# Regrouping the projection, convolution and step-size work inside the chunks of a two-layer selective-scan kernel

## The chip, the cores and the metric

The kernel runs on one NeuronCore of a Trainium2 chip. The figure is device time in microseconds (us): before the change the median of three runs is 2723.3 us (2721.56 to 2725.22). A profile is one execution by itself; its times are read within that execution.

The engines are TensorE (PE for its matmuls, PEld for its weight loads), VectorE (DVE), ScalarE (ACT), GpSimd (POOL) and SyncE (SP, which issues DMAs). Each works through its own instructions in order and waits on semaphores that the others raise.

## The reference, cut to what matters

Input is one sequence x of 4096 tokens by 256. Two layers follow, each of them:

```python
x = x + _block(_rmsnorm(x, norm_w[i]), ...)

xz = einsum('bld,ed->ble', x, in_w)            # 256 -> 1024
xb, z = split(xz, 2)                           # 512 each
xb = silu(causal_conv4(xb, cw) + cb)           # 4 taps, per channel
dbc = einsum('ble,re->blr', xb, xp_w)          # 512 -> 16 + 16 + 16
delta, Bm, Cm = ...                            # the three parts of dbc
delta = softplus(einsum('blr,er->ble', delta, dtw) + dtb)
dA = exp(delta[..., None] * -exp(a_log))       # 512 channels x 16 states
mi = delta[..., None] * Bm[:, :, None, :] * xb[..., None]
# per token:  v = 0.6 * v + mi_t ;  h = dA_t * h + v ;  y_t = sum_n h * C_t
y = (ys + dp * xb) * silu(z)
return einsum('ble,de->bld', y, ow)            # 512 -> 256
```

After the layers come a layer norm with a residual, an expert stage (8 experts, each takes the 1024 tokens that score highest) and a last layer norm. The change does not touch those.

## The kernel before, in words

Both layers are one loop over 32 chunks of 256 tokens, 16 for each layer. In a chunk the 512 channels are 4 tiles `et` of 128 partitions, and the 256 tokens are 4 blocks `b` of 64. One of the 16 pairs (et, b) is a unit, `u`. Every engine has a `main(g, c)` for chunk c that runs the 16 units in order and, between them, other work from a table called `items`; such a place between two units is a slot here. In PE's table the item stands behind unit u, in DVE's and POOL's ahead of it. ACT has no units; its `items` is simply a list.

- PE: `v_unit` (L823) makes the v recurrence of a unit for 16 states x 64 tokens in one of the two PSUM tiles `pv`. It may start once DVE has ended the scan of unit u - 2.
- DVE: `scan_unit` adds the carried state (L992), scans (L998, two halves) and prepares the next block's start (L1003). At the end of a channel tile `first_boundary` (L980) waits until ACT has all of dA of the next tile, and the copy and clearing of its first column (L589, L591).
- ACT: `exps` (L584) writes dA, 16 instructions for a tile; `da[et]` is free again when the sum over states of the chunk before has been taken (`n_sum`, L838, which needs a `seed` of pY by ACT, L425, and three accumulating DMAs of POOL).
- POOL: `times_c` (L1099) multiplies h by C and issues those DMAs.

The tags in the tables say for which chunk an item works: "own" for c, "front" for c + 1, "pre" for c + 2, "back" for c - 1, "late" for c - 2. For a later chunk PE has `x_transpose` (xT, L686), `x_part` (two x projections, L694), `conv` (four, L724), `x_proj` (L746), `dt_proj` (L756), `b_transpose` (L769), `u_block` (L785 to L794) and `mid_state` (L805). For its own chunk it has `z_part` (L694), and `out_proj` (L857) for an earlier one. The step-size chain is `dt_proj` on PE, `softplus_in` on ACT (L534 to L540), `softplus_sum` on DVE (L929), `softplus_ln` on ACT (L545), then `correction`, `step_size` and `step_input` on DVE (L934, L942, L953).

All PE results that ACT reads at once go through a ring of two PSUM tiles, `pp`. Each use is a job with a number, PE may fill the ring for job j once ACT has read job j - 2 (`ring`), and the functions `job_xt` to `job_z` give the numbers. The input of the convolution, `xb`, lies in the same buffer `tmp3` as the softplus term `t3`, and its output in `tmp1`, where the softplus works too.

Of the kernel before, what the change touches and what calls it, by code (L numbers as in the profile page):

```python
# [53 lines left out]
B_ROW, DT_ROW, C_ROW = 32, 64, 80  # L54
# [11 lines left out]
P_DTB = P_CB + ET  # L66
P_DP = P_DTB + ET
# [34 lines left out]
def job_xt(g, k):  # L102

    return JOBS * g - (0 if k == 0 else 2 if k == 1 else 6)


def job_x(g, k, i):

    return JOBS * g + (1 + i if k == 0 else i - 1 if k == 1 else (-5, -2)[i])


def job_conv(g, k, i):

    return JOBS * g + i + (3 if k == 0 else 1)


def job_xp(g):

    return JOBS * g + 5


def job_dt(g, i):

    return JOBS * g + 6 + i


def job_u(g, k, b):

    return JOBS * g + (8 + b if k in (0, GC - 1) else (10, 11, 13, 14)[b])


def job_z(g, c, i):

    return JOBS * g + i + (12 if c == GC - 1 else 17)


def build_mamba(nc, ins, seq):

    with ExitStack() as ctx:
# [21 lines left out]
        xk = sb("xk", [P, TC])  # L161
# [8 lines left out]
        tmp3 = sb("tmp3", [P, ET * (TC + TAPS - 1)])  # L170
        xb = tmp3[:, :].rearrange("p (e t) -> p e t", e=ET)
        t3 = tmp3[:, 0:ET * TC].rearrange("p (e t) -> p e t", e=ET)
# [63 lines left out]
        AHEAD = {"own": 0, "front": 1, "pre": 2, "back": -1, "late": -2}  # L236
# [21 lines left out]
        def _(sp):  # L258
# [17 lines left out]
            def load_x(g, c):  # L276
                if c:

                    sp.wait_ge(s["proj_done"], job_xt(g - 1, c - 1) + 1)
                    take_waits(sp, s["waited_sp"])  # L280
                if c <= NC:
                    sp.wait_ge(s["x_copied"], 16)
                if c >= NC:
                    sp.wait_ge(s["xo_stored"], 16 * (g - (NC - 1)))
                    take_waits(sp, s["waited_sp"])
                sp.dma_start(x_in[:], seq[bass.ds(g * TC, TC), :].rearrange(
                    "(j p) d -> p j d", p=P)).then_inc(s["x_loaded"], 16)

            def store_c(g, c):
                q = c % 2  # L290
                sp.wait_ge(s["proj_read"], job_xp(g) + 1)
# [48 lines left out]
            def main(g, c):  # L340
                if c == NC - 2:

                    sp.wait_ge(s["proj_done"], job_x(NC - 1, NC - 1, 1) + 1)
                    load_w_x(1)
                for kind, f in items:
                    d = 3 if kind == "pre2" else AHEAD[kind]
                    if f is load_c and c == NC - 2:

                        sp.wait_ge(s["proj_done"], job_dt(NC - 1, 1) + 1)
                        load_w_xp(1)  # L350
                    if f is load_c and c == NC - 1:

                        sp.wait_ge(s["proj_done"], job_z(NC - 1, NC - 1, 1) + 1)
# [8 lines left out]
            def front(g, c):  # L362
                sp.wait_ge(s["proj_done"], job_xt(0, 0) + 1)
# [15 lines left out]
        def _(act):  # L379
# [28 lines left out]
            def set_next_diag(g, c):  # L408

                if c == NC - 2:  # L410
                    act.wait_ge(s["proj_done"], job_conv(NC - 1, NC - 1, 1) + 1)
                    set_diag(1)

            def seed(et):


                def f(g, c):
# [4 lines left out]
                    if et == ET - 1:  # L422
                        act.wait_ge(s["xk_done"], g + 1)
                    of = xk[:] if et == ET - 1 else xc[c % 2][:, et, :]
# [4 lines left out]
            def square(g, c):  # L429
                act.wait_ge(s["x_loaded"], 16 * (g + 1))  # L430
                for j in range(TJ):
                    i = act.activation(xnT[c % 2][:, j, :], x_in[:, j, :], ACT.Square,
                                       accum_out=ssq[:, j:j + 1])
                i.then_inc(s["sq_done"], 1)

            def x_norm(g, c):
                act.wait_ge(s["sq_done"], g + 1)
# [9 lines left out]
            def halo_front(g, c):  # L447
                if c:
                    act.wait_ge(s["dl_done"], g)
# [4 lines left out]
            def xnT_scale(g, c):  # L454
                q, j = c % 2, job_xt(g, c)
                slot = job_xt(0, c) % 2
                if c >= 2:
                    act.wait_ge(s["proj_done"], job_z(g - 2, c - 2, 1) + 1)
# [6 lines left out]
            def xb_copy(i):  # L465
                def f(g, c):
                    slot = job_x(0, c, i) % 2
                    act.wait_ge(s["proj_done"], job_x(g, c, i) + 1)
# [4 lines left out]
            def z_silu(i):  # L473
                def f(g, c):
                    q, slot = c % 2, job_z(0, c, i) % 2
                    if i == 0 and c >= 2:
                        act.wait_ge(s["gate_done"], ET * (g - 1))
                    act.wait_ge(s["proj_done"], job_z(g, c, i) + 1)
# [4 lines left out]
            def halo_keep(g, c):  # L483
                act.wait_ge(s["proj_read"], job_x(g, c, 1) + 1)
# [3 lines left out]
            def conv_out(i):  # L488
                def f(g, c):
                    slot = job_conv(0, c, i) % 2  # L490
                    act.wait_ge(s["proj_done"], job_conv(g, c, i) + 1)
                    for e in range(2):
                        et = 2 * i + e
                        o = act.activation(t1[:, et, :], pp[slot][:, e, :], ACT.Identity,  # L494
# [4 lines left out]
            def xc_silu(g, c):  # L499
                q = c % 2  # L500
                act.wait_ge(s["proj_read"], job_conv(g, c, 1) + 1)
                if c >= 2:
                    act.wait_ge(s["seeded"], ET * (g - 1) - 1)
                    act.wait_ge(s["xk_done"], g - 1)
                act.activation(xc[q][:], t1, ACT.Silu).then_inc(s["xc_done"], 1)

            def keep_xc(g, c):
                if c:
                    act.wait_ge(s["seeded"], ET * g)
                act.activation(xk[:], xc[c % 2][:, ET - 1, :], ACT.Copy).then_inc(s["xk_done"], 1)  # L510
# [4 lines left out]
            def dbc_copy(g, c):  # L515
                act.wait_ge(s["proj_done"], job_xp(g) + 1)
                if c:
                    act.wait_ge(s["c_stored"], 16 * g)
                act.activation(dbc[:, :, TIME_ROW:KU], flat[job_xp(0) % 2][0:DBC, 0:TC].rearrange(
                    "p (b t) -> p b t", b=NB), ACT.Copy).then_inc(s["proj_read"], 1)  # L520

            def softplus_in(g, c):
# [5 lines left out]
                for i in range(2):  # L528
                    j = job_dt(0, i)
                    act.wait_ge(s["proj_done"], job_dt(g, i) + 1)  # L530
# [6 lines left out]
                act.wait_ge(s["proj_read"], job_dt(g, 1) + 1)  # L537
                act.activation(t1, t1, ACT.Exp, scale=-1.0).then_inc(s["exp_neg_done"], 1)
                act.wait_ge(s["exp_neg_done"], g + 1)
                act.activation(t3, t1, ACT.Identity, bias=one_col[:, 0:1]).then_inc(s["one_plus_done"], 1)  # L540
# [6 lines left out]
            def ut_copy(b):  # L547


                def f(g, c):  # L550
                    q, j = c % 2, job_u(0, c, b)
                    if b == 0 and c >= 2:
                        act.wait_ge(s["v_done"], NU * (g - 1))
                    act.wait_ge(s["proj_done"], job_u(g, c, b) + 1)
# [11 lines left out]
            def mid_copy(g, c):  # L566

                q, j = c % 2, job_u(0, c, NB - 1)
# [26 lines left out]
            def front(g, c):  # L595
# [17 lines left out]
                for f in (xnT_scale, halo_front, xb_copy(0), xb_copy(1), halo_keep, conv_out(0)):  # L613
                    f(1, 1)

            items = [("front", conv_out(1)),
                     ("own", exps(1, 0, N)),
                     ("own", z_silu(0)),
                     ("own", z_silu(1)),
                     ("back", seed(2)),  # L620
                     ("back", keep_xc),
                     ("front", xc_silu),
                     ("pre", square),
                     ("own", exp_ln),
                     ("front", dbc_copy),
                     ("pre", x_norm),
                     ("own", exps(2, 0, 8)),
                     ("front", softplus_in),
                     ("back", seed(3)),
                     ("own", exps(2, 8, 12)),  # L630
                     ("front", softplus_ln),
                     ("own", exps(2, 12, N)),
                     ("pre", xnT_scale),
                     ("own", exps(3, 0, 8)),
                     ("own", seed(0)),
                     ("own", set_next_diag),
# [1100 lines left out]
```

## Time and profile before

| | before |
|---|---|
| median of 3 runs | 2723.3 us |
| profiled execution | 2718.49 us |
| span of its instructions | 2716.7 us |
| PE, DVE, POOL, ACT busy, share of the span | 84%, 71%, 70%, 66% |
| granted TensorE clock, mean | 0.907 |

The span holds a short start, then the 32 chunks up to about 2,280 us, then the experts. From the first `step_input` at 40.0 us to the last at 2165.7 us there are 31 chunks, 68.57 us for each.

Each row of a timeline is a start, a duration and an instruction, or several merged (xN). The records of one engine overlap a little, since its instructions are pipelined, so where several follow closely the price of one is better read as the distance to the start of the next. "Idle" in brackets is how long the engine stood before it, and for whom. A PE row names two records for each matmul written here.

### The profile page before, as it was taken

To read this page: it belongs to the slowest core of one execution; us is meant where nothing else is said; L and a number is where in the kernel's file an instruction comes from. 1 tells how busy PE (TensorE), PEld (TensorE's weight loads), DVE (VectorE), ACT (ScalarE), POOL (GpSimd) and SP (SyncE) were. 2 spreads that over 40 slices of the span, in tenths; PEclk is the share of its full clock that TensorE was granted. 3 is DMA by queue.
4 is the path that set the end of the run, shared out by engine and by line. 5 is a ranking of instruction groups with operands and counts; after the bars stand their busy time and mean duration, and the time that the engine had idled before them with its cause. 6 is when DMAs were issued, how large, how long until landed. Compare 5 with 4: busy or idle time off the path is not lost. (4 is left out here: it accounts for less than half of the span.)

```text
span 2716.7 us, 35616 instructions
## 1 busy us (share of the span) xinstructions
PE 2268.7 (84%) x10344; PEld 1306.0 (48%) x10344; DVE 1915.5 (71%) x3026; ACT 1796.5 (66%) x4082; POOL 1913.9 (70%) x1039
## 2 busy tenths in 40 slices
PE   6888888888888888888888888888888874439994
PEld 3444444444444444544444444444444433426662
DVE  1777777787777778777777777777777783562222
ACT  5777777777777778777777777777777752202223
POOL 0677777777777777777777777777777781017773
PEclk7889999999999999999999999999999886559997
DMA  4588888888888888888888888888888898304556
GB/s 136 85 145 150 148 152 147 150 148 151 150 150 150 150 149 163 154 148 159 152 152 151 150 150 150 150 150 150 150 150 150 148 164 221 124 16 94 103 102 153
DMA packets 294127, 388.05 MB, mean 143 GB/s; under 512 B 16800, under 2 KB 206496, under 8 KB 293984
## 3 DMA queue, kind: packets, MB, share of 16 engines
q0 software_dynamic: 215120, 255.89, 61.7%
q1 hardware_dynamic: 77344, 130.65, 14.4%
q8 instruction: 39, 0.64, 0.1%
q10 hardware_dynamic: 1584, 0.54, 0.1%
q14 instruction: 40, 0.33, 0.0%
HBM read 122.26 MB, written 34.08 MB: 58 GB/s over the span
## 5 line engine op out<-in xcount | busy, mean ns | idle before, releaser
L1099 POOL TENSOR_TENSOR da<-da,cb 128x1024 f32<-128x1024 f32 x512 | 1387.8, 2710 | 430.1 <-DVE hlast L1011 228.6
L998 DVE TENSOR_TENSOR_SCAN da<-da,pv 128x512 f32<-128x512 f32 x1024 | 1193.9, 1208 | 17.7
L823 PE MATMUL pv<-mv,ut 64*128 64x256 f32 x4096 | 754.0, 450 | 206.2 <-DVE da L998 171.8
L584 ACT ACTIVATE da<-dl,rate 128x256 f32<-128x256 f32 x2048 | 850.0, 496 | 18.1 <-PE pY L838 10.5
L823 PEld LDWEIGHTS pv<-mv,ut 64*128 64x128 f32 x4096 | 329.0, 195 | 613.7 <-DVE da L998 265.2
L992 DVE TENSOR_TENSOR pv<-pv,first 128x16 f32<-128x16 f32 x512 | 91.5, 179 | 360.9 <-PE pv L823 353.1
L694 PE MATMUL pp<-xnT,w_in 128*128 128x256 f32 x1024 | 287.2, 429 | 1.9 <-ACT xnT L461 1.9
L694 PEld LDWEIGHTS pp<-xnT,w_in 128*128 128x128 f32 x1024 | 208.1, 214 | 81.8 <-issue 50.6
L724 PE MATMUL pp<-tmp,wdiag 128*128 128x256 f32 x1024 | 245.9, 388 | 0.0
L724 PEld LDWEIGHTS pp<-tmp,wdiag 128*128 128x128 f32 x1024 | 186.7, 189 | 82.9 <-issue 60.6
L1107 POOL DMA_DIRECT2D da<-da x128 | 166.2, 1299 | 83.4 <-POOL da L1099 82.3
L1130 POOL DMA_DIRECT2D da<-da x128 | 212.3, 1659 | 5.1 <-DMA da<-da 4.7
L1646 POOL DMA_INDIRECT x2s<-x_table,token x64 | 62.0, 969 | 207.3 <-DVE gate L1594 187.4
L838 PE MATMUL pY<-da,ident 128*128 128x256 f32 x512 | 146.2, 410 | 55.8 <-DMA da<-da 30.1
L1118 POOL DMA_DIRECT2D da<-da x128 | 165.2, 1291 | 7.7 <-DMA da<-da 7.7
L559 ACT ACTIVATE ut<-pp 96x512 f32<-96x512 f32 x126 | 74.5, 591 | 128.7 <-PE pp L794 126.0
L838 PEld LDWEIGHTS pY<-da,ident 128*128 128x128 f32 x512 | 91.8, 195 | 115.7 <-issue 96.7
L1323 ACT ACTIVATE xeT<-pX 128x512 f32<-128x512 f32 x32 | 17.6, 595 | 194.4 <-PE pX L1410 194.4
L791 PE MATMUL pp<-ut,mv 128*16 128x512 f32 x252 | 134.3, 615 | 6.5 <-ACT ut L557 2.1
L1657 POOL DMA_INDIRECT x_total<-x2s,token x64 | 120.0, 1875 | 27.5 <-issue 18.9
L469 ACT ACTIVATE tmp<-pp 128x512 f32<-128x512 f32 x64 | 38.2, 597 | 142.0 <-PE pp L694 142.0
L494 ACT ACTIVATE tmp<-pp,prm 128x256 f32<-128x256 f32 x128 | 53.6, 470 | 115.9 <-PE pp L724 115.1
(163 smaller groups left out, 2835.0 us busy)
## 6 DMA issues: line engine op xcount, KB each, us to landing
da<-da POOLq DMA_DIRECT2D x128, 1024.0 KB, 8.3
cb<-c_rows SPq DMA_DIRECT2D x128, 512.0 KB, 5.8
da<-da POOLq DMA_DIRECT2D x128, 512.0 KB, 5.9
da<-da POOLq DMA_DIRECT2D x128, 256.0 KB, 6.9
xo<-seq SPq DMA_DIRECT2D x32, 256.0 KB, 4.4
seq<-xo SPq DMA_DIRECT2D x32, 256.0 KB, 2.2
w<-in_w SPq DMA_DIRECT2D x16, 512.0 KB, 5.4
x_in<-seq SPq DMA_DIRECT2D x31, 256.0 KB, 2.8
```

Source lines behind the costliest of these rows:

```text
L584: ins_ = act.activation(da[et][:, :, n, :], dl[q][:, et, :].rearrange("p (b t) -> p b t", b=NB), ACT.Exp, scale=rate[c // NC][:, et, n:n + 1])
L694: mm = pe.matmul(pp[slot][:, e, :], w_in[:, k, m:m + P], xnT[q][:, k, :], start=(k == 0), stop=(k == DK - 1))
L724: mm = pe.matmul(pp[slot][:, e, :], wdiag[:, et, k, :], xb[:, et, k:k + TC], start=(k == 0), stop=(k == TAPS - 1))
L791: mm = pe.matmul(flat[slot][0:N, :], mv[from_q][from_b][:, :, HT], ut[from_q][from_b][:], start=True, stop=True)
L823: return pe.matmul(pv[u % 2][:, to, k * HT:(k + 1) * HT], ut[q][b][rows, et * P:(et + 1) * P], mv[q][b][rows, to, 0:HT], start=True, stop= ...
L838: mm = pe.matmul(pY[:, 0:TC], ident[:], da[et][:, :, n, :], start=False, stop=(n == LEFT - 1), skip_group_check=True)
L998: dve.tensor_tensor_scan(a[:, to], a[:, to], v[:, to], 0.0, ALU.mult, ALU.add).then_inc(s["scan_done"], 1)
L1099: pool.tensor_tensor(h, h, cb[:, b, :], ALU.mult).then_inc(s["p_done"], 1)
L1107: pool.dma_start(to[:, :, 0:N // 2, :], to[:, :, N // 2:N, :], accum_op=ALU.add).then_inc(s["halves_added"], 16)
L1118: pool.dma_start(da[et][:, :, 0:N // 4, :], da[et][:, :, N // 4:N // 2, :], accum_op=ALU.add).then_inc(s["quarters_added"], 16)
L1130: pool.dma_start(da[et][:, :, 0:N // 8, :], da[et][:, :, N // 8:N // 4, :], accum_op=ALU.add).then_inc(s["eighths_added"], 16)
L1657: pool.indirect_dma_start(total, bass.IndirectOffsetOnAxis(ap=token[:, e, g:g + 1], axis=0), oe[q][:, g, :], None, compute_op=ALU.add).the ...
```

## The change

- `xb`, `t3` and a new tile `cv` for the convolution's output are buffers of their own; the squares of the input norm go to a tile `squares`. Waits that kept the shared buffers apart go, others on the new ones come.
- Ring jobs get new numbers (`at`, `job`), in the new order of the work.
- PE, ACT and DVE get new `items`. All four convolutions of c + 2 come in main(c), before the `u_block`s of c + 1. The norm of the input is done three chunks ahead ("far").
- The bias of `dt_proj` is a row of the weight, against a row of ones in `dbc` (rows 16 and 80; C moves from row 80 to row 48). `softplus_in` then has no bias and takes 512 columns at once: 4 instructions in place of 8.
- `xk` keeps two channel tiles for `seed` in place of one.

```diff
+JOBS_IN = {"z": 0, "xp": 2, "dt": 3, "xt": 5, "x": 6, "conv": 8, "u": 10}
...
-        tmp3 = sb("tmp3", [P, ET * (TC + TAPS - 1)])
...
+        xb = sb("xb", [P, ET, TC + TAPS - 1])
+        t3_ = sb("t3", [P, ET, TC])
+        t3 = t3_[:]
+        cv = sb("cv", [P, ET, TC])
...
             def halo_front(g, c):
                 if c:
-                    act.wait_ge(s["dl_done"], g)
+                    act.wait_ge(s["proj_done"], job("conv", g - 1, c - 1, 1) + 1)
                     act.wait_ge(s["halo_set"], g)
...
                 act.activation(dbc[:, :, TIME_ROW:KU], flat[at("xp", c) % 2][0:DBC, 0:TC].rearrange(
-                    "p (b t) -> p b t", b=NB), ACT.Copy).then_inc(s["proj_read"], 1)
+                    "p (b t) -> p b t", b=NB), ACT.Identity,
+                               bias=prm[c // NC][0:DBC, P_ONE:P_ONE + 1]).then_inc(s["proj_read"], 1)
...
-                    for e in range(2):
-                        et = 2 * i + e
-                        bias = prm[c // NC][:, P_DTB + et:P_DTB + et + 1]
-                        act.activation(t1[:, et, :], pp[j % 2][:, e, :], ACT.Abs, bias=bias)
-                        last = act.activation(dl[q][:, et, :], pp[j % 2][:, e, :], ACT.Relu, bias=bias)
-                    last.then_inc(s["proj_read"], 1)
...
+                    act.activation(t1[:, 2 * i:2 * i + 2, :], pp[j % 2][:], ACT.Abs)
+                    act.activation(dl[q][:, 2 * i:2 * i + 2, :], pp[j % 2][:], ACT.Relu).then_inc(s["proj_read"], 1)
...
+            items = [("own", z_silu(0)),
                      ("own", z_silu(1)),
+                     ("front", xc_silu),
+                     ("own", exp_ln),
+                     ("own", exps(1, 0, 10)),
+                     ("front", dbc_copy),
+                     ("own", exps(1, 10, N)),
                      ("back", seed(2)),
+                     ("own", set_next_diag),
+                     ("front", softplus_in),
+                     ("pre", xnT_scale),
                      ("own", exps(2, 0, 8)),
+                     ("front", softplus_ln),
                      ("back", seed(3)),
+                     ("own", exps(2, 8, N)),
                      ("pre", halo_front),
                      ("pre", xb_copy(0)),
+                     ("pre", xb_copy(1)),
+                     ("pre", halo_keep),
+                     ("own", keep_xc),
+                     ("own", exps(3, 0, 4)),
+                     ("pre", conv_out(0)),
...
+            items = [(0, "back", n_sum(1)),
+                     (0, "own", z_part(0)),
+                     (1, "own", z_part(1)),
+                     (2, "late", out_proj(0)),
+                     (2, "late", out_proj(1)),
+                     (3, "front", x_proj),
                      (4, "back", n_sum(2)),
+                     (4, "front", dt_proj),
+                     (5, "pre", x_transpose),
+                     (6, "pre", x_part(0)),
+                     (7, "pre", x_part(1)),
+                     (7, "pre", conv(0)),
                      (8, "back", n_sum(3)),
+                     (8, "pre", conv(1)),
                      (9, "front", b_transpose),
+                     (9, "pre", conv(2)),
+                     (10, "pre", conv(3)),
                      (11, "front", u_block(0)),
                      (12, "front", u_block(1)),
                      (12, "own", n_sum(0)),
                      (13, "front", u_block(2)),
                      (14, "front", u_block(3)),
...
             items = [(1, "back", gate(1)),
                      (3, "own", zero_carry),
+                     (4, "late", residual),
                      (5, "back", gate(2)),
-                     (7, "late", residual),
-                     (7, "front", softplus_sum),
-                     (8, "front", correction),
-                     (9, "front", step_size),
+                     (6, "front", softplus_sum),
+                     (7, "front", correction),
+                     (8, "front", step_size),
```

Two places show the new order in the second chunk. First PE, before, behind unit 13 up to the end of that chunk's convolutions (L785 to L794 are `u_block`, L694 the second x projection, L724 the convolutions):

```order
L694 MATMUL pp<-xnT,w_in 128x256 x4
L785 MATMUL pp<-ident,tmp 96x128 x4
L791 MATMUL pp<-ut,mv 16x512
L794 MATMUL pp<-ut,mv 16x512
L823 MATMUL pv<-mv,ut 128x8x32 x4
L785 MATMUL pp<-ident,tmp 96x128 x4
L791 MATMUL pp<-ut,mv 16x512
L794 MATMUL pp<-ut,mv 16x512
L724 MATMUL pp<-tmp,wdiag 128x256 x4
L823 MATMUL pv<-mv,ut 128x8x32 x4
L805 MATMUL pp<-ut,mv 16x512
L724 MATMUL pp<-tmp,wdiag 128x256 x8
```

And PE after the change, behind unit 5 (L680 is the transpose of the input, L688 the x projections, L715 the convolutions, L829 `n_sum`, L814 `v_unit`):

```order
L680 MATMUL pp<-ident,x_in 128x128 x4
L814 MATMUL pv<-mv,ut 128x8x32 x4
L688 MATMUL pp<-xnT,w_in 128x256 x4
L814 MATMUL pv<-mv,ut 128x8x32 x4
L688 MATMUL pp<-xnT,w_in 128x256 x4
L715 MATMUL pp<-xb,wdiag 128x256 x4
L814 MATMUL pv<-mv,ut 128x8x32 x4
L829 MATMUL pY<-da,ident 128x256 x2
L715 MATMUL pp<-xb,wdiag 128x256 x4
```

The x projections and convolutions have moved from the last slots to slots 6 to 10, and the first convolution now stands directly behind the second x projection, ahead of unit 8.

On ACT, before, the copy of the first x projection (L469) stands behind eight exponentials of tile 3, the seed of tile 0 (L425) and the halo (L452):

```order
L584 ACTIVATE da<-dl,rate 128x4x64 x4
L589 ACTIVATE a<-da 128x64
L591 ACTIVATE da<-zcol 128x64
L461 ACTIVATE xnT<-pp,prm 128x256 x2
L584 ACTIVATE da<-dl,rate 128x4x64 x8
L425 ACTIVATE pY<-xc,prm 128x256
L452 ACTIVATE tmp<-halo 128x4x3
L469 ACTIVATE tmp<-pp 128x2x256
```

After, that copy (L461, the halo is L444) stands behind the exponentials of tile 2 (L577), the softplus logarithm (L538) and a seed (L414); L453 scales the transposed input:

```order
L453 ACTIVATE xnT<-pp,prm 128x256 x2
L577 ACTIVATE da<-dl,rate 128x4x64 x8
L538 ACTIVATE tmp<-t 128x1024
L414 ACTIVATE pY<-xk,prm 128x256
L577 ACTIVATE da<-dl,rate 128x4x64 x8
L582 ACTIVATE a<-da 128x64
L584 ACTIVATE da<-zcol 128x64
L444 ACTIVATE xb<-halo 128x4x3
L461 ACTIVATE xb<-pp 128x2x256 x2
```

Both x projections are now copied one after the other, half a channel tile of exponentials earlier than the first was; between the scaling of the input and the copies stand 16 exponentials and the logarithm.

## Rows read from the trace of the kernel before

**Rows 1.** Busy by stretch: length, then PE, PEld, DVE, ACT, POOL busy, clock, DMA

```profile
589.00:592.00 3.00, 2.93 (x10) 1.96 (x9) 2.93 (x6) 0.61 (x2) 3.00 (x3) 0.50 0.74 125
...
1180.00:2150.00 970.00, 860.04 (x3987) 476.44 (x3986) 769.07 (x1151) 744.29 (x1706) 768.75 (x399) 0.95 0.84 150
```

**Rows 2.** Groups by line, 200 to 2100 us: busy, mean ns, idle before them

```profile
L992 DVE TENSOR_TENSOR pv<-pv,first 128x16 f32<-128x16 f32 x444 | 79.4, 179 | 309.6 <-PE pv L823 302.4 <-DVE first L1003 1.7
...
L980 DVE TENSOR_TENSOR first<-a,hlast 128x16 f32<-128x16 f32 x107 | 17.4, 163 | 54.6 <-ACT da L591 54.6
```

**Rows 3.** Timeline of DVE in a steady chunk: start, duration, [idle before]

```profile
559.12 0.18 DVE L992 TENSOR_TENSOR pv<-pv,first 128x16 f32<-128x16 f32 x1
559.33 2.33 DVE L998 TENSOR_TENSOR_SCAN da<-da,pv 128x512 f32<-128x512 f32 x2
...
562.01 0.18 DVE L992 TENSOR_TENSOR pv<-pv,first 128x16 f32<-128x16 f32 x1
```

**Rows 4.** Timeline of PE in steady chunks

```profile
526.24 0.64 PE L785 MATMUL pp<-ident,tmp 128*96 128x128 f32 x4
...
527.79 1.47 PE L823 MATMUL pv<-mv,ut 64*128 64x256 f32 x8
529.20 0.64 PE L785 MATMUL pp<-ident,tmp 128*96 128x128 f32 x4
...
531.86 1.13 PE L838 MATMUL pY<-da,ident 128*128 128x256 f32 x4
532.92 1.47 PE L823 MATMUL pv<-mv,ut 64*128 64x256 f32 x8
...
542.56 2.00 PE L724 MATMUL pp<-tmp,wdiag 128*128 128x256 f32 x8
544.48 1.47 PE L823 MATMUL pv<-mv,ut 64*128 64x256 f32 x8
545.89 1.04 PE L805 MATMUL pp<-ut,mv 64*16 64x512 f32 x2
546.86 3.72 PE L724 MATMUL pp<-tmp,wdiag 128*128 128x256 f32 x16
...
566.44 1.94 PE L746 MATMUL pp<-xc,w_xp 128*96 128x256 f32 x8 [0.36 <-ACT xc L505]
...
571.63 1.13 PE L756 MATMUL pp<-dbc,w_dt 32*128 32x256 f32 x8
```

**Rows 5.** The same, where PE had stood idle

```profile
583.02 1.47 PE L823 MATMUL pv<-mv,ut 64*128 64x256 f32 x8 [2.48 <-DVE da L998]
584.43 0.55 PE L769 MATMUL pD<-ident,dbc 96*128 96x96 f32 x4
587.84 2.52 PE L823 MATMUL pv<-mv,ut 64*128 64x256 f32 x8 [2.86 <-DVE da L998]
590.28 2.91 PE L694 MATMUL pp<-xnT,w_in 128*128 128x256 f32 x8
```

**Rows 6.** Timeline of ACT in a steady chunk

```profile
561.40 0.31 ACT L589 ACTIVATE a<-da 128x64 f32<-128x64 f32 x1
...
563.36 1.09 ACT L479 ACTIVATE sz<-pp 128x512 f32<-128x512 f32 x2
...
576.34 1.06 ACT L538 ACTIVATE tmp<-tmp 128x1024 f32<-128x1024 f32 x1
577.43 1.15 ACT L540 ACTIVATE tmp<-tmp,one_col 128x1024 f32<-128x1024 f32 x1
578.48 0.46 ACT L425 ACTIVATE pY<-xk,prm 128x256 f32<-128x256 f32 x1
...
583.73 0.82 ACT L461 ACTIVATE xnT<-pp,prm 128x256 f32<-128x256 f32 x2
584.44 3.29 ACT L584 ACTIVATE da<-dl,rate 128x256 f32<-128x256 f32 x8
```

**Rows 7.** DMA issues, from the page: KB each, median us to landing

```profile
da<-da POOLq DMA_DIRECT2D x128, 256.0 KB, 6.9
```

More of the change, by code:

```diff
@@ L99, in unit, with at, job @@
     return divmod(u, NB)
[L102 to L134, printed above, removed]
+JOBS_IN = {"z": 0, "xp": 2, "dt": 3, "xt": 5, "x": 6, "conv": 8, "u": 10}
+FRONT_0 = {"xt": 0, "x": 1, "conv": 3, "xp": 5, "dt": 6, "u": 8}
+FRONT_1 = {"xt": 12, "x": 13, "conv": 15}
+FRONT = 17
+def at(kind, k, i=0):
+    if k == 0 and kind in FRONT_0:
+        return FRONT_0[kind] + i
+    if k == 1 and kind in FRONT_1:
+        return FRONT_1[kind] + i
+    m = k - {"z": 0, "xp": 1, "dt": 1, "u": 1, "xt": 2, "x": 2, "conv": 2}[kind]
+    gone = 5 if m == GC - 2 and kind == "u" or m == GC - 1 else 0
+    return FRONT + JOBS * m + JOBS_IN[kind] + i - gone
+def job(kind, g, k, i=0):
+    return JOBS * g + (at(kind, k, i) - JOBS * k)
 def build_mamba(nc, ins, seq):
@@ L234, in chunks @@
             return run
-        AHEAD = {"own": 0, "front": 1, "pre": 2, "back": -1, "late": -2}
+        AHEAD = {"own": 0, "front": 1, "pre": 2, "far": 3, "back": -1, "late": -2}
         def there(kind, c):
@@ L612, in front @@
                 mid_copy(0, 0)
-                for f in (xnT_scale, halo_front, xb_copy(0), xb_copy(1), halo_keep, conv_out(0)):
+                for f in (xnT_scale, halo_front, xb_copy(0), xb_copy(1), halo_keep, conv_out(0), conv_out(1)):
                     f(1, 1)
-            items = [("front", conv_out(1)),
-                     ("own", exps(1, 0, N)),
-                     ("own", z_silu(0)),
+                square(2, 2)
+                x_norm(2, 2)
+            items = [("own", z_silu(0)),
                      ("own", z_silu(1)),
-                     ("back", seed(2)),
[L621 to L626, printed above, removed]
+                     ("front", xc_silu),
[3 more added lines that the diff above has]
+                     ("own", exps(1, 10, N)),
+                     ("back", seed(2)),
+                     ("own", set_next_diag),
+                     ("front", softplus_in),
+                     ("pre", xnT_scale),
                      ("own", exps(2, 0, 8)),
-                     ("front", softplus_in),
+                     ("front", softplus_ln),
                      ("back", seed(3)),
[L630 to L636, printed above, removed]
+                     ("own", exps(2, 8, N)),
                      ("pre", halo_front),
                      ("pre", xb_copy(0)),
-                     ("own", exps(3, 8, N)),
+                     ("pre", xb_copy(1)),
[3 more added lines that the diff above has]
+                     ("pre", conv_out(0)),
+                     ("own", seed(0)),
+                     ("own", exps(3, 4, N)),
+                     ("pre", conv_out(1)),
                      ("front", ut_copy(0)),
@@ L699, in f @@
                 def f(g, c):
-                    j = job_x(0, c, i)
-                    slot = ring(job_x(g, c, i), j if c == 0 else 2 + j % 2)
+                    slot = ring("x", g, c, i)
                     if i == 0:
@@ L713, in f @@
                     i, e = divmod(et, 2)
-                    slot = job_conv(0, c, i) % 2
+                    slot = at("conv", c, i) % 2
                     if starts_layer(c):
@@ L870, in front @@
                 mid_state(g, c)
-                for f in (x_transpose, x_part(0), x_part(1), conv(0), conv(1), conv(2)):
+                for f in (x_transpose, x_part(0), x_part(1), conv(0), conv(1), conv(2), conv(3)):
                     f(g + 1, 1)
-            items = [(0, "front", conv(3)),
-                     (0, "back", n_sum(1)),
-                     (2, "own", z_part(0)),
-                     (3, "own", z_part(1)),
-                     (4, "back", n_sum(2)),
-                     (4, "front", x_proj),
-                     (5, "late", out_proj(0)),
-                     (5, "front", dt_proj),
-                     (6, "late", out_proj(1)),
-                     (7, "pre", x_transpose),
+            items = [(0, "back", n_sum(1)),
[4 more added lines that the diff above has]
+                     (3, "front", x_proj),
+                     (4, "back", n_sum(2)),
+                     (4, "front", dt_proj),
[3 more added lines that the diff above has]
+                     (7, "pre", conv(0)),
                      (8, "back", n_sum(3)),
+                     (8, "pre", conv(1)),
                      (9, "front", b_transpose),
-                     (10, "pre", x_part(0)),
+                     (9, "pre", conv(2)),
+                     (10, "pre", conv(3)),
                      (11, "front", u_block(0)),
```

161 lines of the change are left out of this document (81 added, 80 removed).

## Prediction

> **What bounds the kernel now.** I first read the busy time of a long stretch of steady chunks [rows 1]: in 970 us PE is busy 860, DVE 769, POOL 769, ACT 744, and the clock is 0.95. So nobody is full, and PE is nearest. The groups by line say what DVE, which owns the scans, waits for [rows 2]: 302.4 us for PE's `v_unit` and 54.6 us for ACT's clearing of dA, in 27.7 chunks (1900 us by 68.57), which is 10.9 and 2.0 us in each. I then read one chunk engine by engine.
>
> DVE takes 2.89 us from one unit to the next where nothing is between (559.12 to 562.01) [rows 3]. `v_unit` takes PE 1.41 us (527.79 to 529.20, and 544.48 to 545.89) [rows 4]. So a slot has some 1.5 us of PE for other work before DVE waits. The last slots hold far more: a u block of 2.66 us with a convolution of 1.92 us, then `mid_state` 0.97 us with two convolutions. In the middle of the chunk it is the other way: DVE has the step-size chain between its units and PE idles 2.48 and 2.86 us [rows 5]. The change moves PE's load from the crowded slots to the empty ones.
>
> **What it would give if only PE and DVE counted.** For each unit, v(u+1) ends 1.41 us after the later of v(u) plus its item and scan(u-1); scan(u) starts at the later of v(u) and the scan before plus DVE's item, and lasts to the next start 2.8 us. Worked through the 16 units with the old tables, this gives 68.4 us for a chunk, where the profile has 68.57. With the new tables it gives 62.4 us. That would be the full gain, 28 steady chunks by 6.2 us, about 170 us.
>
> **What the new order asks of ACT.** But the order has two places where PE, in order, now waits for something late in ACT's list. To find them I walk the loop from the end of v(0) of a chunk, with prices that are distances between starts.
>
> (a) PE runs on: n_sum 1.06 (531.86 to 532.92) [rows 4], z 1.92, v, z 1.92, v, two out_proj 3.85, v, x_proj 1.86. A projection, an output projection and a convolution have the same number of matmuls of the same shape and are taken at 1.92 (542.56 to 544.48), x_proj from 566.44 to its successor [rows 4]. With three v at 1.41 this ends at 14.8. ACT has its tables, z, xc and ten exponentials done by about 13, so it waits here.
>
> (b) ACT: `dbc_copy` and handoff 0.4, six exponentials of tile 1 at 0.41 (8 take 3.29) 2.45, copy and clearing of the column 0.6 (two of 0.31), seed(2) 0.45 [rows 6]. That is 18.7. DVE needs that clearing already at about 15.5, so it waits near 3 us.
>
> (c) PE, idle since 16.2, does n_sum(2), which needs the seed, 1.1, and three quarters of dt_proj 0.8 [rows 4]. That is 20.6 with the handoff.
>
> (d) ACT: four Abs and Relu of 512 columns, taken from the two z instructions of 512 columns, which take 1.09 together [rows 6]: 2.1. Exp 1.09 and 1 + exp 1.05 (576.34 to 577.43 to 578.48), xnT 0.71 (583.73 to 584.44), eight exponentials 3.29, logarithm 1.0 (as the Exp of the same width), seed(3) 0.4, eight exponentials 3.29, copy and clearing 0.5, halo 0.15, xb_copy(0) 0.6, handoff 0.1 [rows 6]. The sum is 14.3, so the first x projection is in `xb` at 34.9. PE had its second x projection done at about 31, and `conv(0)` stands next in its queue, ahead of v(8): PE idles 4.0 us, and DVE, which has long ended scan 7, waits behind it.
>
> (e) PE from conv(0) to the last v: four convolutions 7.7, nine v 12.7, two n_sum 2.1, b_transpose 0.55 [rows 5], u blocks 1.55 (526.24 to 527.79), 2.66 and twice 2.5, mid_state 0.97 [rows 4], 33.2 in all. DVE's 2.9 a unit plus its chain fits beside it, slot by slot, so PE sets the time.
>
> The loop closes at 14.8 + 3.9 + 1.9 + 14.3 + 33.2 = 68.1 us: the spread frees 6 us of DVE's waiting and the wait for `xb_copy`, with the one for the seed, takes it back. The squares and the norm, now at the end of ACT's list, cost 2.4 us there; they lie in the 1.6 us by which ACT is early at (a) and in the wait for z, and add nothing. POOL's sums arrive: eighths(1) lands, by 6.9 us to landing [rows 7], about 1 us ahead of its n_sum, the nearest of them. If that cover goes, each us late is a us of the chunk.
>
> **The clock.** PE's wait of 2.48 us leaves the next v at 1.47 us; the one of 2.86 us after it leaves v at 2.52 and the projection at 2.91, and the granted clock is 0.50, 1.2 GHz, in that stretch [rows 1, 5]. This costs 1.0 and 1.0 us, 2.0 in all. The new wait is 4.0 us in one piece, and what follows it is the stretch where PE sets the time, so the cost is paid in full. Bounds: nothing if the clock stays up, and 4 us if the wait at (c) costs the same; I take one fall, 2.0, as its row is the nearest. A chunk is then 70.1 us.
>
> The Trainium skill ("TensorE: Matmul & The Clock Gate", Part 1) says that for modeling "the ramp penalty is <1% of a typical kernel span". By that all falls of this kernel together would cost under 27 us, and the forecast would be at most about 2740 us. The rows say 2.0 us in each chunk before already, near 56 us in 28 chunks, which is 2%; I go by the rows. The page's section on oscillation, that a loop with a long wait in each turn pays the fall in each turn, agrees with them.
>
> **Other edits.** Softplus in 4 instructions instead of 8: 8 instructions of 256 columns, at the 0.41 of an exponential of that width 3.3 us, against 2.1, some 1 us of ACT, on the path at (d) and counted there. The bias row adds no matmul row beyond the 32 that are read already: 0. `keep_xc` twice as wide: +0.1 us, at a place where ACT waits for n_sum(3): 0. The separate buffers remove waits that were on nobody's path in the rows, and allow the order. `set_next_diag` once writes 16 tiles of 0.3 us, now ahead of `softplus_in` on the path: +5 us once. Start and end: three more ACT items before the first main chunk, +3, and fewer late ones, -3.
>
> **The sum.** The change is 70.1 - 68.6 = +1.5 us a chunk, by 28 chunks +42, and +5: 2718.5 + 47 = 2765 for the profiled execution (span and the 1.8 us around it). The median of the runs is 4.8 us above the profiled one, so 2770.
>
> **The rivals.**
> 1. The clock stays up at (d)/(e), or the fall comes while PE idles. Then a chunk is 68.1 and the total 2723 - 28 x 0.5 + 5 = 2715, faster by 0.3%; with ACT 0.3 us later or earlier than in my walk, 2723 or 2707. For it: the wait of 2.48 us cost nothing. Against it: 2.86 did. 17%.
> 2. ACT is not late, as the merged softplus or shorter handoffs bring `xb_copy` forward, and the gain of the two-engine walk comes through: between 62.4 and 66 us a chunk, 2550 to 2655, faster. For it: that walk met the time of before within 0.2 us. Against it: it would need ACT to be over 2 us faster in 18. 13%.
> 3. Both waits of PE cost a fall, or the low clock lasts longer: 1.5 to 3 us more a chunk, 2812 to 2854, slower still. For it: the whole of (c) is on the path. Against it: 2.48 us after full work did not do it. 15%.
> 4. POOL's DMAs land late for n_sum(1) or n_sum(2) and take the place of the other waits: 1 us late gives 2798. It decides from 7.9 us to landing on. It lies inside the range. 5%, the forecast itself 50%.
>
> **How the numbers follow.** Below about 0.2% (5 us) this kernel's runs can't be told apart. The likeliest case is 2770; its own range, from 0.8 us a chunk either way, is 2748 to 2792. The range reaches down into rival 1 and up into rival 3: 2700 to 2820. Faster: rival 2 and half of rival 1 and little else, 23%; same 9%; slower 68%.
>
> **What would show it.** In the profile after: DVE's waits for PE's v in slots 13 to 15 gone, from 10.9 us a chunk to about half, now before v(8); a wait of PE for ACT's xb copy of about 4 us in every chunk and one for ACT's pY seed of about 2.5; DVE's wait for ACT's clearing at tile 1 near 3 us; v and convolution at twice their length behind the long wait. Softplus in four ACT instructions of about 0.5 us. The prediction is wrong if PE's wait for the xb copy is under 2 us, or if matmuls behind it run at full clock.

## The result: 3.3% slower

The changed kernel takes 2811.89 us (median of 4 runs, 2802.99 to 2825.91), the kernel before 2722.43 us beside it. The ratio is 1.0334, with a 95% interval of 1.0289 to 1.0378. The forecast was 2770 us, slower, in a range of 2700 to 2820: the direction holds, and so do the two waits for ACT, but the loss is 89 us where 47 were forecast, and the time lies 8 us below the upper end of the range. The profiled execution of the changed kernel has a span of 2801.2 us.

First, busy time over the same 970 us of steady chunks as in [rows 1]. The columns are length, PE, PEld, DVE, ACT and POOL busy with the instructions counted, granted clock, DMA share and GB/s.

```profile
1180.00:2150.00 970.00, 870.85 (x3812) 477.22 (x3810) 750.73 (x1103) 700.61 (x1571) 756.75 (x382) 0.91 0.81 145
```

PE did fewer instructions (3812 against 3987) and was busy longer (871 us against 860): the granted clock fell from 0.95 to 0.91. DVE, ACT and POOL are less busy than before.

Next, who waited for whom from 208 to 2200 us in the changed kernel: total us, times, longest.

```profile
DVE pv L983 <- PE pv L814: 261.1, 185, 4.5
...
DVE first L971 <- ACT da L584: 135.8, 55, 3.1
...
PE pY L829 <- ACT pY L414: 75.0, 28, 2.7
...
PE pp L715 <- ACT xb L461: 56.0, 28, 3.7
PE pY L829 <- DMA da<-da: 41.8, 28, 5.4
```

The second column shows that these last three are there in each of the 28 chunks: `n_sum(2)` for ACT's seed (L414), `conv(0)` for ACT's copy of the first x projection (L461), and `n_sum(1)` for POOL's accumulating DMA. DVE's waits for PE's `v_unit` went down only a little, to 9.3 us a chunk from 10.9 (the forecast had them at about half), and its wait for ACT's clearing rose, from the 54.6 us of [rows 2] to 135.8.

A chunk of the kernel before is almost the same each time (68.2 to 68.3 us for most). In the changed kernel the distances between two `step_input` vary from 68.4 to 75.4 us, and from the first (41.65) to the last (2249.6) the mean is 71.2 us. The next rows are PE in a chunk of 68.7 us, the three waits and what follows each.

```profile
534.82 1.97 PE L715 MATMUL pp<-xb,wdiag 128*128 128x256 f32 x8 [1.20 <-ACT xb L461]
536.71 1.47 PE L814 MATMUL pv<-mv,ut 64*128 64x256 f32 x8
...
566.05 1.47 PE L814 MATMUL pv<-mv,ut 64*128 64x256 f32 x8
568.06 1.13 PE L829 MATMUL pY<-da,ident 128*128 128x256 f32 x4 [0.53 <-DMA da<-da]
...
582.52 1.47 PE L814 MATMUL pv<-mv,ut 64*128 64x256 f32 x8
586.70 1.12 PE L829 MATMUL pY<-da,ident 128*128 128x256 f32 x4 [2.70 <-ACT pY L414]
587.76 1.61 PE L747 MATMUL pp<-dbc,w_dt 32*128 32x256 f32 x8
589.30 2.52 PE L814 MATMUL pv<-mv,ut 64*128 64x256 f32 x8
591.75 1.12 PE L680 MATMUL pp<-ident,x_in 128*128 128x128 f32 x4
592.80 2.52 PE L814 MATMUL pv<-mv,ut 64*128 64x256 f32 x8
595.24 3.59 PE L688 MATMUL pp<-xnT,w_in 128*128 128x256 f32 x8
```

Behind the wait of 2.70 us at 586.70 `v_unit` takes 2.52 us instead of 1.47, twice, and the projection 3.59. The stretches around it have the granted clock in the column behind POOL:

```profile
583.00:586.00 3.00, 0.93 (x8) 0.30 (x4) 0.33 (x1) 2.94 (x9) 1.33 (x2) 1.00 0.44 66
...
589.00:592.00 3.00, 2.93 (x11) 1.26 (x10) 1.29 (x4) 2.58 (x5) 2.35 (x2) 0.50 0.22 46
592.00:595.00 3.00, 2.93 (x12) 1.48 (x11) 2.93 (x5) 2.97 (x6) 2.86 (x3) 0.50 1.11 188
595.00:598.00 3.00, 3.00 (x9) 2.22 (x8) 2.97 (x4) 3.00 (x8) 2.99 (x1) 0.50 1.05 154
```

The clock is at 0.50 for the 9 us shown. ACT in the chunk before, up to the end of what conv(0) waits for:

```profile
520.67 0.60 ACT L526 ACTIVATE tmp<-pp 128x512 f32<-128x512 f32 x1 [4.24 <-PE pp L747]
521.17 0.59 ACT L527 ACTIVATE dl<-pp 128x512 f32<-128x512 f32 x1
...
525.63 3.29 ACT L577 ACTIVATE da<-dl,rate 128x256 f32<-128x256 f32 x8
...
530.17 3.29 ACT L577 ACTIVATE da<-dl,rate 128x256 f32<-128x256 f32 x8
...
534.10 1.06 ACT L461 ACTIVATE xb<-pp 128x512 f32<-128x512 f32 x2
```

From 520.67 to 534.82, where `conv(0)` starts, are 14.15 us, with ACT busy nearly throughout: the piece (d) of the forecast, 14.3 us.

### The profile page after: what moved, and what is told of

It is laid out like the page before. It is cut to its first block and busy times, and to the rows that moved or that the text cites. A ratio compares the mean times of both kernels' runs of the same rounds, so it can differ in the third digit from the quotient of the medians.

```text
span 2801.2 us, 35571 instructions
## 1 busy us (share of the span) xinstructions
PE 2367.3 (85%) x10344; PEld 1353.9 (48%) x10344; DVE 1947.8 (70%) x3026; ACT 1779.8 (64%) x3962; POOL 1965.8 (70%) x1039
## 5 line engine op out<-in xcount | busy, mean ns | idle before, releaser
L577 ACT ACTIVATE da<-dl,rate 128x256 f32<-128x256 f32 x2048 | 850.6, 497 | 128.7 <-PE pY L829 122.5
L814 PE MATMUL pv<-mv,ut 64*128 64x256 f32 x4096 | 787.4, 464 | 48.5 <-DVE da L989 13.8
L814 PEld LDWEIGHTS pv<-mv,ut 64*128 64x128 f32 x4096 | 336.8, 201 | 526.0 <-PE pv L814 262.3
L715 PE MATMUL pp<-xb,wdiag 128*128 128x256 f32 x1024 | 262.6, 402 | 59.2 <-ACT xb L461 59.2
L688 PE MATMUL pp<-xnT,w_in 128*128 128x256 f32 x1024 | 300.5, 445 | 3.0 <-ACT xnT L453 3.0
L829 PE MATMUL pY<-da,ident 128*128 128x256 f32 x512 | 161.0, 442 | 154.6 <-ACT pY L414 84.1
L688 PEld LDWEIGHTS pp<-xnT,w_in 128*128 128x128 f32 x1024 | 220.1, 223 | 77.1 <-issue 33.9
L715 PEld LDWEIGHTS pp<-xb,wdiag 128*128 128x128 f32 x1024 | 195.6, 198 | 107.0 <-ACT xb L461 67.4
L829 PEld LDWEIGHTS pY<-da,ident 128*128 128x128 f32 x512 | 94.0, 204 | 226.8 <-issue 155.2
L971 DVE TENSOR_TENSOR first<-a,hlast 128x16 f32<-128x16 f32 x120 | 19.5, 162 | 147.0 <-ACT da L584 147.0
L994 DVE TENSOR_TENSOR first<-a,da 128x16 f32<-128x16 f32 x384 | 112.5, 293 | 13.1
```

The lines of the kernel that those rows point to most:

```text
L577: ins_ = act.activation(da[et][:, :, n, :], dl[q][:, et, :].rearrange("p (b t) -> p b t", b=NB), ACT.Exp, scale=rate[c // NC][:, et, n:n + 1])
L688: mm = pe.matmul(pp[slot][:, e, :], w_in[:, k, m:m + P], xnT[q][:, k, :], start=(k == 0), stop=(k == DK - 1))
L715: mm = pe.matmul(pp[slot][:, e, :], wdiag[:, et, k, :], xb[:, et, k:k + TC], start=(k == 0), stop=(k == TAPS - 1))
L814: return pe.matmul(pv[u % 2][:, to, k * HT:(k + 1) * HT], ut[q][b][rows, et * P:(et + 1) * P], mv[q][b][rows, to, 0:HT], start=True, stop= ...
L829: mm = pe.matmul(pY[:, 0:TC], ident[:], da[et][:, :, n, :], start=False, stop=(n == LEFT - 1), skip_group_check=True)
```

## The experiments

Ten kernels, each timed beside the kernel before; where a gain against the changed kernel is given, it is the difference of their two ratios to the kernel before. Theory A: PE, in order, waits twice a chunk for items that stand late in ACT's list, and pays for the wait and for the low clock behind it. Theory B: the loss comes from POOL's adds that land late.

### e1: the seed earlier

```diff
                      ("own", exps(1, 0, 10)),
+                     ("back", seed(2)),
                      ("front", dbc_copy),
                      ("own", exps(1, 10, N)),
-                     ("back", seed(2)),
```

> The changed kernel with ACT's seed(2) moved ahead of dbc_copy (and so ahead of six exponentials of tile 1). Theory A (PE's two waits for ACT set the chunk, each at the price of the wait and of the clock fall behind it): n_sum(2) no longer waits for the seed (2.7 us a chunk now), dt_proj ends 2.4 us earlier and softplus_in starts when the clearing of tile 1 is done; the wait for the xb copy stays near 3.5 to 4 us. 28 chunks by 2.4 is 67 us, and up to 28 more from the clock: 2720 to 2750 us. Theory B (the changed kernel is slow because POOL's accumulating DMAs land late and PE waits for them in n_sum(1); ACT's waits are hidden by it): no change, 2800 to 2820 us.

Measured: 2731.89 us, ratio to before 1.0022 (1.0002 to 1.0043). One line moved in ACT's list takes back nearly all of the 3.3%. The wait of `n_sum(2)` for the seed is gone. The wait for xb, which theory A said would stay, is 79.1 us in total from 208 to 2150 us, against 54.4 in the changed kernel over the same stretch: PE, no longer held up in front of it, comes to it earlier. The wait for the DMA is nearly what it was (39.5 us in 30 waits), so B alone is out.

### e2: the copy of the first x projection earlier

```diff
                      ("front", softplus_ln),
+                     ("pre", halo_front),
+                     ("pre", xb_copy(0)),
                      ("back", seed(3)),
                      ("own", exps(2, 8, N)),
-                     ("pre", halo_front),
-                     ("pre", xb_copy(0)),
                      ("pre", xb_copy(1)),
```

> The changed kernel with ACT's halo and xb_copy(0) moved ahead of seed(3) and the last eight exponentials of tile 2. Theory A: xb is there 4.2 us earlier, conv(0) doesn't wait, the wait of PE for xb is gone, that for the seed stays, with the clock fall behind it. 1.5 to 3.5 us a chunk less: 2710 to 2770 us. Theory B: 2800 to 2820 us.

Measured: 2771.05 us, 1.0177 (1.0159 to 1.0194), 43 us less than the changed kernel by the ratios, 1 us above the range that was expected. The wait for xb is gone, the one for the seed stays in every chunk, and the mean clock of the run is 0.869, lower than the 0.882 of the changed kernel.

### e3: both

The edits of e1 and e2 together.

> Both moves of ACT together. Theory A: the two savings add, since they are on one loop, and both reasons for a clock fall go: a chunk of 64 to 66 us instead of 71.2, 2610 to 2670 us, faster than the kernel before. Theory B: no faster than 2780 us.

Measured: 2650.76 us, 0.9737 (0.9718 to 0.9756). By the ratios the two moves alone gain 85 and 43 us, together 163. They do more than add, as they are on one loop: with the seed late, PE comes to `conv(0)` late too, and part of the wait for xb is hidden by that and by slow matmuls. With the seed early the whole of it shows, 79.1 us in e1, and e3 is 78 us faster than e1. From 208 to 2150 us this version has these waits of PE left:

```profile
PE pY L829 <- DMA da<-da: 63.8, 34, 5.6
...
PE pp L688 <- ACT xnT L453: 1.9, 5, 0.5
...
PE pp L715 <- ACT xb L461: 0.3, 1, 0.3
```

The wait for the DMA is now the largest.

### e4: matmuls in the wait

```diff
+            def keep_warm(g, c):
+                slot = ring("dt", g, c, 0)
+                take_waits(pe, s["waited_pe"])
+                for k in range(5):
+                    pe.matmul(pp[slot][:, 0, :], ident[:], xnT[0][:, 0, :], start=True, stop=True)
...
+                     (4, "front", keep_warm),
                      (4, "back", n_sum(2)),
                      (4, "front", dt_proj),
```

`dt_proj` no longer waits for the ring itself, since `keep_warm` has done so.

> The changed kernel with five matmuls of 128x256 (about 2.4 us at the full clock) put into PE's wait for seed(2), into a ring slot that the next projection overwrites. Theory A: the waits of PE's neighbours stay, PE no longer idles there, so the low clock behind it (v and the projection at twice their length) goes and the chunk loses 1 to 2 us, or it moves behind the wait for xb and nothing is gained: 2750 to 2810 us. If the clock has no part in the result: 2812 us or a little more.

Measured: 2789.88 us, 1.0246 (1.0204 to 1.0287), 24 us less than the changed kernel, though the two intervals almost touch, with a mean clock of 0.915 instead of 0.882. PE in one of its chunks:

```profile
576.27 2.43 PE L745 MATMUL pp<-xnT,ident 128*128 128x256 f32 x10
579.05 1.12 PE L836 MATMUL pY<-da,ident 128*128 128x256 f32 x4 [0.35 <-ACT pY L414]
580.10 1.13 PE L754 MATMUL pp<-dbc,w_dt 32*128 32x256 f32 x8
```

Work that computes nothing (L745) makes the kernel faster: the sum behind it starts no sooner relative to ACT's seed, and `dt_proj` takes 1.13 us instead of 1.61. Part of the gain is taken back by the next waits: PE now waits 49.8 us in total for ACT's xnT, against 1.0 before, and 73.5 for xb. From 200 to 2000 us the mean clock is 0.96 where the changed kernel has 0.91, so more than half of the time at the low level is gone and only 24 us come of it. The low clock is a real part of the loss, but most of what it takes here would otherwise be spent waiting for ACT; the order is the larger part.

### e5: the bias row and the wide softplus alone, on the kernel before

```diff
-                        act.activation(t1[:, et, :], pp[j % 2][:, e, :], ACT.Abs, bias=bias)
-                        last = act.activation(dl[q][:, et, :], pp[j % 2][:, e, :], ACT.Relu, bias=bias)
...
+                    act.activation(t1[:, 2 * i:2 * i + 2, :], pp[j % 2][:], ACT.Abs)
+                    act.activation(dl[q][:, 2 * i:2 * i + 2, :], pp[j % 2][:], ACT.Relu).then_inc(s["proj_read"], 1)
```

> The kernel before with one part of the change alone: the step bias as a weight row, C at row 48, and softplus_in in four instructions of 512 columns instead of eight of 256. My theory: ACT's 0.8 to 1 us a chunk lies off the path there, since PE is full from slot 10 on, so 2723 us within 6. Rival: the step-size chain is on the path of the kernel before too, 0.8 by 28 chunks less, 2700 us.

Measured: 2725.0 us, 1.0006 (0.9989 to 1.0022). No difference that can be measured. ACT's saving lay off the path there.

### e6: n_sum(1) behind the first z projection, on the changed kernel

```diff
-            items = [(0, "back", n_sum(1)),
-                     (0, "own", z_part(0)),
+            items = [(0, "own", z_part(0)),
+                     (0, "back", n_sum(1)),
```

> The changed kernel with one row of PE's table moved: n_sum(1) stands behind z_part(0) in slot 0, so 1.9 us later. Theory A2 (beside ACT's two waits, the late landing of POOL's last add for tile 1 costs PE 1.5 us a chunk, and at times a fall of the clock): that wait goes, 1.5 to 2.5 us a chunk less, 2745 to 2775 us. If the landing moves later with PE, or ACT's waits take up what is gained: 2800 to 2812 us.

Measured: 2748.19 us, 1.0094 (1.0064 to 1.0123), 65 us less than the changed kernel. PE's waits there, 208 to 2150 us:

```profile
PE pY L829 <- ACT pY L414: 72.5, 27, 2.7
PE pp L715 <- ACT xb L461: 59.3, 28, 3.7
PE pY L829 <- DMA da<-da: 12.1, 5, 3.5
```

The wait for the landing fell from 41.8 us in 28 chunks to 12.1 in 5, ACT's two waits are as they were. The gain of 65 us is larger than the 30 us of waiting that went. The two profiled executions are 44 us apart (2802.99 and 2758.57), and the trace of the changed kernel nearly accounts for that: behind 7 of its 28 landing waits the clock falls, and there `n_sum(2)` starts 20.1 to 21.1 us after `n_sum(1)` instead of 18.5 to 18.7, 12 us in all. The row of the longest of these waits:

```profile
1207.61 2.05 PE L829 MATMUL pY<-da,ident 128*128 128x256 f32 x4 [5.42 <-DMA da<-da]
```

It is in the longest chunk, 75.4 us, and `n_sum` behind the wait takes 2.05 us instead of 1.13. So the landing that theory B named is a second cause beside A, not instead of it.

### e7: the edits of e1, e2 and e6

> The two moves on ACT (seed(2) and the first xb copy early) and n_sum(1) behind z_part(0). A2: the wait for the landing, 64 us in all in the run with the two moves, goes, and some falls of the clock with it: a chunk of 63.5 to 65 us, 2580 to 2620 us. Otherwise 2650 us as with the two moves.

Measured: 2579.25 us, 0.9486 (0.946 to 0.9512), 68 us less than e3 and just below the expected range. The wait for the landing does not go: from 208 to 2000 us it is 32.8 us in 37 waits, where e3 has 58.2 in 30. The mean clock of 200 to 2000 us rises from 0.96 to 0.98.

### e8: n_sum(1) another slot later

```diff
-            items = [(0, "back", n_sum(1)),
-                     (0, "own", z_part(0)),
+            items = [(0, "own", z_part(0)),
                      (1, "own", z_part(1)),
+                     (1, "back", n_sum(1)),
...
-            items = [(1, "back", gate(1)),
+            items = [(2, "back", gate(1)),
```

> As the run with all three, but n_sum(1) one slot later, behind z_part(1) in slot 1, and gate(1) ahead of unit 2 instead of unit 1. Where the landing is still late by over 1.9 us at times, this takes the rest: 2570 to 2610 us, 0 to 15 us less than with all three. If it delays ACT's exponentials of tile 1 (they need n_sum(1)) or the gate, it is slower than with all three.

Measured: 2559.25 us, 0.941 (0.9386 to 0.9434), 20 to 21 us less than e7, more than the 0 to 15 expected. It has both edits of ACT as well. The wait for the landing is 18.1 us in 22 waits up to 2000 us. Its busy time in steady chunks:

```profile
1180.00:2000.00 820.00, 771.19 (x3646) 425.23 (x3644) 722.63 (x1067) 675.26 (x1521) 715.11 (x369) 0.98 0.91 163
```

PE is busy 94% of the stretch at a clock of 0.98. Its late chunks take 61.3 to 63.5 us, where the walk with only PE and DVE had 62.4 for the change's own tables, which differ a little from these.

### e9: conv(0) one slot later, on the changed kernel

```diff
-                     (7, "pre", conv(0)),
                      (8, "back", n_sum(3)),
+                     (8, "pre", conv(0)),
                      (8, "pre", conv(1)),
```

> The changed kernel with conv(0) moved from slot 7 to slot 8, behind n_sum(3), ACT's order as changed. Theory A: the wait for the xb copy costs what it does because PE takes its work in order and v(8) and n_sum(3) stand behind conv(0); now these 2.4 us are done inside the wait, DVE gets v(8) early, and 1.5 to 2.4 us a chunk go: 2740 to 2770 us. Rival: PE's total of work sets the chunk wherever the wait stands, 2800 to 2812 us.

Measured: 2769.02 us, 1.0201 (1.0151 to 1.0251), 36 us less than the changed kernel and within what was expected. The wait for xb goes down to 6.0 us in 5 chunks (208 to 2000 us) though ACT's list is the same: v(8) and `n_sum(3)` now lie in it. The seed's wait and the DMA's (69.6 and 43.9 us) are untouched, which bounds the gain. Its four runs spread over 39 us, so the size of the gain is rough.

### e10: more exponentials into ACT's wait

```diff
-                     ("own", exps(1, 0, 10)),
+                     ("own", exps(1, 0, 13)),
...
-                     ("own", exps(1, 10, N)),
+                     ("own", exps(1, 13, N)),
```

On top of e8.

> The best version so far (both moves on ACT, n_sum(1) in slot 1) with thirteen instead of ten exponentials of tile 1 ahead of dbc_copy, where ACT waits 1.1 us for x_proj. If DVE's wait for tile 1 (3 us a chunk) or the start of softplus_in is on the path: 0.5 to 1 us a chunk less, 2530 to 2545 us. If PE alone sets the chunk there: 2559 us; if x_proj's copy is now late for dt_proj: 2560 to 2575 us.

Measured: 2548.17 us, 0.9358 (0.9329 to 0.9388). The intervals of e8 and e10 just touch, so 11 to 14 us of gain are likely and not certain; the time lies above the 2530 to 2545 us expected and below the 2559 of the rival that PE alone sets the chunk. PE now waits for ACT's xnT instead, in 27 chunks (41.9 us up to 2000 us).

It is the fastest of all, 6.4% faster than the kernel before and 9% faster than the changed one, with all of the change's parts in it, five rows of tables moved and one split shifted.

## Why the prediction was right, and where it was short

The two waits for ACT were forecast and are there. The size came out 42 us short, for two reasons: a term put at nothing (POOL's landing) and falls of the clock at places where none was forecast. That the time still lies in the range is in part luck: the range reached to 2820 for rival 3, of which only a part came true.

- **The gain without ACT, 62.4 us a chunk.** The changed kernel never shows it, but e8, in which ACT is hardly late any more, does: 61.3 to 63.5 us. The rival that gave it for the change itself (ACT is not late) was false.
- **Pieces (a) and (b).** From the end of v(0) (567.46) x_proj's successor is reached at 582.52: 15.06 us, with 0.53 of waiting for the DMA; forecast 14.8. The seed then lets `n_sum(2)` start at 586.70, 19.2 after v(0); forecast 18.7 and a handoff. PE's wait before it is 2.70, forecast about 2.5. DVE's wait for the clearing is 3 us, as forecast.
- **Piece (c).** `dt_proj` is at the low clock, and ACT starts `softplus_in` at 589.39, 2.7 us after 586.70; forecast 1.9. The forecast let this wait pass without a fall, as the 2.48 us of [rows 5] did. This step failed: the clock falls here, behind 2.5 to 2.7 us, in every one of the 28 chunks. It is the part of rival 3 that came true.
- **Piece (d).** 14.15 us against 14.3. The wait at its end was forecast at 4.0 us in every chunk. It is 56.0 us in 28, so 2.0 on average: 3.5 to 3.7 in five chunks, 1.0 to 3.0 in the others, and below 2 in 16. The reason is the fall at (c), which makes PE itself arrive later. In the five it is over before the x projections (1.99 us each); in the chunk shown it reaches into them (3.59 at 595.24). By the prediction's own sign, a wait below 2 us, this step was wrong in most chunks. Yet the wait is on the path: e2 and e9, which take it alone, gain 43 and 36 us, and e3 gains 78 over e1.
- **Piece (e).** From 534.82 to 567.46, 32.6 us; forecast 33.2. The pieces, (d) and (e) taken from the chunk before, close at 15.1 + 4.2 + 2.7 + 14.1 + 32.6 = 68.7 us; forecast 68.1, and 70.1 with the clock. This is one of the short chunks; the mean is 71.2.
- **POOL's DMAs**, the fourth rival, given 5%. This is the term that was missed. The walk took the landing of `eighths(1)` at 6.9 us [rows 7] and so had 1 us to spare. But 6.9 is the median over the last adds of all four tiles, and they differ. For tile 1 the trace of the kernel before has a median of 9.7 us already (8.7 to 10.5), for tiles 0, 2 and 3 it has 6.8, 5.7 and 6.9. The issues of tile 1 at 537.94 us before and at 559.27 us after the change:

```profile
da<-da POOLq DMA_DIRECT2D x1, 256.0 KB, 9.6
da<-da POOLq DMA_DIRECT2D x1, 256.0 KB, 8.7
```

  After the change tile 1 has 9.6 us, no more than before, though the median over all rose to 8.1. With 9.7 in place of 6.9 the same walk has `n_sum(1)` waiting 1.8 us in each chunk; measured are 41.8 us in 28, 1.5 each. The row to decide this was in the trace of before. e6 shows the weight, 65 us, which is more than the 42 us by which the forecast fell short.
- **The clock.** The forecast had 2.0 us a chunk, for one fall behind the wait for xb. The size is near and the place is wrong, which is luck. The clock falls behind the seed's wait in all 28 chunks, behind the wait for xb in 11 (`conv(0)` then takes 2.9 to 3.7 us; in the other 17 it has its full-clock 1.97) and behind the landing in 7. What it costs follows from mean distances: 17.5 us from `n_sum(2)` to `conv(0)` where the walk has 16.2, 34.8 to the next `n_sum(1)` where it has 33.2, and 19.1 from there to `n_sum(2)` where it has 18.7. That is 3.3 more, of which 1.5 is the wait for the landing; 1.8 is left, and 1.6 if one starts from the mean of 71.2. Most of it stands behind the seed's wait. This is by subtraction and holds the small errors of the walk too. It is some 45 us, 1.6% of the span, where the rule cited from the Trainium skill ("TensorE: Matmul & The Clock Gate", Part 1) has under 1% (27 us); e4 alone, where filling one of the places gains 24 us, would not refute that rule. In the steady stretch the clock's mean of 0.91 is 18% of the time at the low level, where e8 has 4%.
- **Bias row and softplus.** On the kernel before the two edits change nothing that can be measured (e5). That 1 us of ACT was on the path after the change is part of piece (d), and was not tried by itself.

Seen for the whole: the spread can do what it was made for, as e8 shows, and it exposes ACT's list, whose order was not fitted to it. Two entries of that list and one of PE's stood so that PE had to wait, and PE in order made everything behind it wait.

## What to carry to other kernels

When work is moved between in-order engines, the balance of PE against DVE says only what could be gained. Walk the loop once through every engine's own order, and look for the item at which the fullest engine waits for one that stands late in another's list; here moving a seed of 0.45 us ahead of six exponentials was worth 3%. For each DMA that a sum waits for, read the landing of that very transfer: here a median over four tiles said 6.9 us where the tile in question had 9.7, and one transfer of that tile took 12.5 in the changed kernel.

## What the hardware did that I had not expected

The clock can fall behind a short wait. In e3 PE had been busy without a break from 500 to 529 us, with a granted clock of 1.00 from 515 to 530. Then it waited 1.20 us, and what follows is slower:

```profile
527.72 1.47 PE L814 MATMUL pv<-mv,ut 64*128 64x256 f32 x8
530.40 1.77 PE L829 MATMUL pY<-da,ident 128*128 128x256 f32 x4 [1.20 <-DMA da<-da]
531.96 2.98 PE L688 MATMUL pp<-xnT,w_in 128*128 128x256 f32 x8
534.87 1.47 PE L814 MATMUL pv<-mv,ut 64*128 64x256 f32 x8
```

The `n_sum` has 1.77 us instead of 1.13, the projection 2.98 instead of 1.99. In the changed kernel's chunk above, a wait of 0.53 us at the same place (568.06) did nothing. Of the changed kernel's 28 landing waits the seven longest (2.0 to 5.4 us) have a fall behind them and the 21 shorter ones (up to 1.87 us) have none, but e3 has a fall behind 1.20 us, so the length of the wait does not decide it alone. Why one wait tips it and another does not stays open. The falls differ from chunk to chunk with the same order, which fits that the changed kernel's chunks vary by 7 us and its four runs by 23 us (2802.99 to 2825.91), where the kernel before varies by 6 in the four beside them.

The other is on DVE and POOL. Before, the softplus sum took 3.0 us and the correction 1.2. In the changed kernel it is the other way round:

```profile
525.82 1.22 DVE L920 TENSOR_TENSOR dl<-dl,tmp 128x1024 f32<-128x1024 f32 x1
...
529.90 3.34 DVE L925 SCALAR_TENSOR_TENSOR t<-t,tmp 128x1024 f32<-128x1024 f32 x1 [0.17 <-ACT tmp L538]
```

And POOL's multiplications at the same times:

```profile
526.00 3.26 POOL L1090 TENSOR_TENSOR da<-da,cb 128x1024 f32<-128x1024 f32 x1 [1.44 <-DVE first L994]
529.80 2.35 POOL L1090 TENSOR_TENSOR da<-da,cb 128x1024 f32<-128x1024 f32 x1 [0.54 <-DVE first L994]
```

Who starts first takes its usual time (DVE 1.22, POOL 2.35), and who starts second takes what is left of the other's on top. The Trainium skill ("SBUF — State Buffer") has this as an exclusive lock on a port pair that DVE, with two inputs in SBUF, shares with GpSimd, and this trace agrees in both directions. In these rows it costs DVE some 2 us once, before and after; whether its place matters was not tried.
